# Values of two units in one slot, and an earlier copy of C's row, in a fused decoder block

**Profiler page.** How to read it: one execution, slowest core, us unless ns; L and a number is a source line. 1 busy time by engine, 2 the same in 40 slices (tenths; PEclk the granted TensorE clock), 3 DMA queues, 4 the chain that set the end, 5 groups by cost and what they waited for, 6 DMA issues and landing times. The chain is left out here.

```text
span 1327.8 us, 16178 instructions
## 1 busy us (share of the span) xinstructions
PE 1045.8 (79%) x5469; PEld 574.1 (43%) x5490; DVE 1006.4 (76%) x1006; ACT 746.5 (56%) x1495; POOL 472.7 (36%) x187
## 2 busy tenths in 40 slices
PE   6469887986889799588878967888942278999997
PEld 3135454533445454344555424555421133444443
DVE  2599898567989866798996679889898699544344
ACT  3478686437768754677776267778302143444442
POOL 0035454302555530165454004555565235101010
PEclk9679998997899899889989997999985589999999
DMA  9025554400855460075545206555700510202020
GB/s 305 1 47 109 106 120 94 113 0 16 191 104 103 96 143 2 8 167 105 114 88 127 76 8 147 116 111 104 195 20 32 192 41 0 96 1 95 0 95 32
DMA packets 35241, 116.86 MB, mean 88 GB/s; under 512 B 6352, under 2 KB 7120, under 8 KB 25952
## 3 DMA queue, kind: packets, MB, share of 16 engines
q0 software_dynamic: 9216, 67.11, 25.4%
q1 hardware_dynamic: 25952, 48.80, 10.9%
HBM read 36.21 MB, written 8.39 MB: 34 GB/s over the span
## 5 line engine op out<-in xcount | busy, mean ns | idle before, releaser
L1317 POOL TENSOR_TENSOR ring<-ring,c_sb 128x2048 f32<-128x2048 f32 x44 | 199.5, 4534 | 288.8 <-DVE ring L1097 262.3
L564 PE MATMUL SC<-k_sb,queries 128*128 128x512 f32 (+3 forms) x512 | 189.5, 481 | 25.5 <-ACT queries L806 15.9
L1097 DVE TENSOR_TENSOR_SCAN ring<-dA,ring 128x2048 f32<-128x2048 f32 x44 | 197.1, 4480 | 2.5 <-ACT dA L842 2.5
L842 ACT ACTIVATE dA<-dt,A 128x511 f32<-128x511 f32 x256 | 170.5, 722 | 5.4 <-DVE dA L1178 5.3
L830 ACT ACTIVATE probs<-SC,nmax 128x128 f32<-128x128 f32 (+3 forms) x256 | 132.6, 527 | 42.9 <-DVE nmax L1065 42.7
L604 PE MATMUL AV<-probsT,v_sb 128*64 128x128 f32 x1280 | 103.1, 292 | 60.9 <-DVE heads_out L1079 60.2
L806 ACT ACTIVATE probsT<-TR 128x512 f32<-128x512 f32 (+1 forms) x192 | 100.9, 528 | 70.1 <-PE TR L579 68.6
L1065 DVE TENSOR_REDUCE nmax<-SC 128x2 f32<-128x256 f32 (+3 forms) x128 | 104.3, 815 | 38.2 <-PE SC L566 38.0
L1521 DVE SCALAR_TENSOR_TENSOR hlo<-hid,hscale,hhi 128x512 f16<-128x512 f32 x64 | 68.6, 1080 | 83.8 <-ACT hhi L1580 83.7
L564 PEld LDWEIGHTS SC<-k_sb,queries 128*128 128x128 f32 x512 | 88.6, 208 | 76.1 <-issue 45.4
L579 PE MATMUL TR<-ident,probs 128*128 128x128 f32 x640 | 110.6, 289 | 10.8 <-DVE xs L1049 6.7
(11 more groups left out here) (195 smaller groups left out, 1915.9 us busy)
## 6 DMA issues: line engine op xcount, KB each, us to landing
y<-ring POOLq DMA_DIRECT2D x44, 1024.0 KB, 7.0
y<-padded POOLq DMA_DIRECT2D x20, 1024.0 KB, 7.3
xn<-in_x SPq DMA_DIRECT2D x5, 1024.0 KB, 5.1
zn<-x_scratch SPq DMA_DIRECT2D x5, 1024.0 KB, 7.7
xs<-in_x SPq DMA_DIRECT2D x4, 1024.0 KB, 10.9
queries<-rot SPq DMA_DIRECT2D x64, 64.0 KB, 2.0
x_scratch<-xs SPq DMA_DIRECT2D x4, 1024.0 KB, 5.0
chunk<-in_w_blocks SPq DMA_DIRECT2D x4, 1024.0 KB, 10.0
```

What stands on the lines that cost most here:

```text
L564: mm(o[:, e, 0:keys], q_sb[:, g % 2, 2 * a + e, qt * P:(qt + 1) * P], k_sb[:, g, 0:keys], start=True, stop=False)
L842: last = nc.scalar.activation(dA[s % 2][:, m, 1:S], dt[:, m, 1:S], ACT.Exp, scale=A[:, m, s:s + 1])
L1097: V.tensor_tensor_scan(r, dA[s % 2][:, :, :].rearrange("p m l -> p (m l)"), r, 0.0, ALU.mult, ALU.add)\
L1317: G.tensor_tensor(by_rows(ring[s % 3]), by_rows(ring[s % 3]), c_sb[:, s % 2, :].unsqueeze(1).broadcast_to([P, NI, S]), ALU.mult).then_inc( ...
```

**Starting point.**

| what | value |
|---|---|
| time, median of 3 | 1331.96 us (1328.3 to 1332.53) |
| profiled execution | 1329.63 us, span 1327.8 us |
| PE busy | 1045.8 us, 79% |
| DVE busy | 1006.4 us, 76% |
| ACT busy | 746.5 us, 56% |
| POOL busy | 472.7 us, 36% |

**Reference program.**

```python
# x: (4, 512, 512), four batches of 512 rows
x = x + attention(layernorm(x), ...)       # 16 heads, 4 key/value heads, causal
x = x + state_space(ctx, layernorm(x), ...)
x = x + ffn(layernorm(x), ...)             # weights quantised in blocks of 32

# attention, per head
attn = softmax(where(causal, -inf, q @ k.T / sqrt(128)))
out  = attn @ v                            # v: 512 x 64
# state space, per channel, 16 states n
def step(state, inp):                      # d, u per channel; b, c per state
    d, b, c, u = inp
    state = state * exp(d[..., None] * A) + (d * u)[..., None] * b[:, None, :]
    y = einsum('bdn,bn->bd', state, c)
    return state, y
```

**Modification.** TensorE no longer makes the values product of unit n - 3 in every slot n, behind the first transposes. In even slots it makes those of units n - 4 and n - 3 together, ahead of the transposes; in odd slots it makes none. ScalarE copies the spread row of C in the slot in which TensorE spreads it, behind the copies of the transposed probabilities and ahead of the exponentials; it was the first thing of the slot after.

```diff
@@ TensorE, turn()
                             spread(s).then_inc(b_spread.sem, 1)
+                        if 4 <= n <= UNITS + 2 and n % 2 == 0:
+                            values(i, n - 4)
+                            values(i, n - 3)
                         if 2 <= n <= UNITS + 1:
                             transpose_probs(i, n - 2, (0,))
-                        if 3 <= n <= UNITS + 2:
-                            values(i, n - 3)
                         if scanning:
                             pe.wait_ge(*fed(i, s + 1))
                             spread(NS + s).then_inc(c_spread.sem, 1)
@@ ScalarE, turn()
                         front(i, n, first)
-                        if n - 1 in STEP_AT and STEP_AT[n - 1][1]:
-                            c_copy(i, STEP_AT[n - 1][0])
                         if s >= 0:
                             j = 2 * s + scanning
@@
                         if 2 <= n <= UNITS + 1:
                             probs_evac(i, n - 2)
+                        if scanning:
+                            c_copy(i, s)
                         if 0 <= n < UNITS:
                             exps(i, n)
```

**After the run.** Faster: a run takes 1.3% less time than it did.

The kernel with the change takes 1316.3 us (median of 4, 1311.27 to 1317.11) beside 1332.24 us before. The ratio is 0.9873, with an interval of 0.9836 to 0.9910: faster by 1.3%. The span of the profiled execution is 1314.6 us, 13.2 us shorter.

What follows compares the result with a forecast made beforehand. Inside a batch's 32 units VectorE was taken as the bound where not starved. From 1332 us, 23 us of its waits for scores come off and 8 us for doubled values are added: 1317 us, range 1303 to 1332.

Steps and rivals of the forecast that it cites:

- The step that VectorE's waits for scores are what can be won: Inside a batch's 32 units: VectorE waits 38.0 us for scores, 24 times; some 60%, 23 us, was expected back.
- The step that TensorE's wait for VectorE's read of the values' bank causes these waits: Ahead of the values: TensorE's waits sum to 60.2 us and delay the next scores; nearly all should go with pairing.
- The step that the earlier copy of C's row delays exponentials by at most its 0.6 us and often fills a wait: On ScalarE, ahead of the exponentials: the copy costs them at most 0.6 us and often fills the wait for the maximum.
- The step that the late copy behind the normalisation of 2.93 us makes TensorE's spread and the next row maximum late, for 1.60 us: Once per batch: TensorE's next spread waits 2.96 us for the copy, and the row maximum at 464.85 waits 1.60 us.
- The step that 23 us come back and the doubled block ahead of the transposes costs 8 us: Over four batches: 23 us of VectorE's waits won, 8 us lost to the added values in even slots; 1317 us.
- The count of 8 even slots per batch in which only a feed hides the doubled block: First half of each batch, behind a 2.3 us feed: 32 slots in all at some 0.25 us, 8 us lost.
- The way to the other side: Doubled values delay transposes, evacuations and exponentials in 64 even slots: 35 us lost against 23 won, 1344 us; slower 0.11.

**Why the time came out as predicted, and where the reasons were off.**

The prediction was 1317 us, in a range of 1303 to 1332, and the kernel took 1316.3 us beside 1332.2 us. The main cause of the gain is the pairing of the values products in even slots. With it alone the kernel took 1308.5 us beside 1333.2 us. The copy of C's row, moved with it ahead of the exponentials, gave about 8 us of that back (1316.3 - 1308.5 = 7.8 us, across two sessions). That forecast and time agree within 1 us is luck: the pairing was priced too low, and the copy, which was to add to the gain, took from it. Intervals below are those between the starts of VectorE's scans of two states.

- The step that VectorE's waits for scores are what can be won: right. VectorE's busy time stayed (1006.4 and 1006.3 us). Its waits for scores fell from 38.0 to 26.4 us, by 11.6 us where 23 us were forecast, while the span fell by 13.2 us. With the pairing alone they fell to 21.2 us. The step also said that TensorE's 60.2 us of waits for VectorE's read do not count by themselves; they fell by 47.7 us.
- The step that TensorE's wait for VectorE's read of the values' bank causes these waits: right, and incomplete. Putting back only this wait in the kernel with the pairing alone costs 10.5 us (1319.0 against 1308.5 us). The remaining gain over the kernel before, 13.1 us, is there with the wait in place. In the timeline of the second batch the even unit's 16 matmuls, 1.97 us, no longer stand between the read and the next scores, which gives 1.9 us in one interval; how much of the 13.1 us this is in all was not tried by itself.
- TensorE's clock made this dearer than the durations at full speed say. Right behind the wait of 5.29 us, the stretch from 440.70 to 445.70 of the kernel before had a granted clock of 0.50, the level of 1.2 GHz (the column behind the five busy times), and 16 values matmuls took 1.97 us where they take 1.09 us at 1.00. The Trainium skill, "TensorE: Matmul & The Clock Gate", section "What's actually happening", has these as the two states of the clock gate; the trace agrees (0.50 and 1.00).

```profile
440.70:445.70 5.00, 4.98 (x27) 3.70 (x27) 2.40 (x2) 1.92 (x7) 1.59 (x3) 0.50 0.91 184
```

- The step that the earlier copy of C's row delays exponentials by at most its 0.6 us and often fills a wait: this failed. The copy alone gives 1.0024 (0.9995 to 1.0053), no gain. With the pairing it costs time: in the interval from state 10 to state 11, 9.5 us before, both edits give 10.7 us and the pairing alone 9.5 us, which over four batches is 4.9 us. In the last batch the exponentials began 1.51 us after the scan of state 10 with both edits and 0.16 us after it with the pairing alone, and they release the bank that TensorE's next scores wait for. With both edits, but the copy behind the exponentials of its slot, the kernel took 1304.9 us, the exponentials began at 0.15 us, and the interval is 9.5 us again.
- The step that the late copy behind the normalisation of 2.93 us makes TensorE's spread and the next row maximum late, for 1.60 us: the size was wrong. With the copy moved in that slot alone the kernel took 1335.6 us (1.0014, 0.9998 to 1.0030). In its second batch TensorE then stood 2.90 us at VectorE's read instead, so the wait that was read from the trace had a second one beside it. With the pairing in place, the copy ahead of the normalisation makes the interval from state 13 to 14 shorter by 0.4 to 0.7 us in three batches (10.0 to 9.5 us in the second). Nor is the normalisation needed: in the last batch, which has none, the interval went from 11.0 to 9.4 us with both edits and to 9.5 us with the pairing alone.
- The step that 23 us come back and the doubled block ahead of the transposes costs 8 us: the sum was right because terms were off against each other. The pairing alone gained 24.7 us with its place ahead of the transposes already in it, where 15 us were forecast for both edits. A loss of that kind is in it: in its profiled execution the intervals of states 2 to 3 and 3 to 4 grew by 6.3 us over the four batches. What made them grow was not tried by itself; with both edits and the pair behind the transposes, that of 3 to 4 stays long (12.8 us, 11.8 us before). The further loss of both edits, in the interval of states 10 to 11, does need the pair ahead of the transposes, and also the early copy: in the second batch it is 9.5 us with the pairing alone, 9.7 us with the copy alone, 9.6 us with both edits and the pair behind the transposes, and 10.7 us only with both edits as made. With the pair behind the transposes the kernel took 1310.7 us, 5.6 us less than with both edits as made; the intervals of the two ratios overlap (0.9808 to 0.9872 and 0.9836 to 0.9910).
- The count of 8 even slots per batch in which only a feed hides the doubled block was near in number, but not in place: of the 16 even slots with a pair, 9 hold no scan (4, 6, 16 to 24, 32 and 34), and most of them lie in the second half.
- The way to the other side, with transposes late in all 64 even slots and 1344 us: it did not happen. Of the 15 intervals of the second batch with the pairing alone, five are shorter by 0.5 us or more, and two are longer (by 2.0 and 0.6 us).

Open is how much of the difference between 1308.5 us (pairing alone) and 1304.9 us (pairing, and the copy in its slot behind the exponentials) is real: 0.9810 (0.9785 to 0.9835) and 0.9793 (0.9751 to 0.9836) don't tell them apart. What share of the 24.7 us is the clock's was not tried by itself.

A second half of the values' bank for the next pair was not tried as a way to free the wait. The Trainium skill, "PSUM — Partial Sum Buffer", section "PSUM bank collisions raise a hardware error", says that two engines may not access one bank in the same partition quadrant at once, even at different addresses. No run here shows it.

**What to carry to other kernels.**

When one engine waits in order for another's read of a shared bank, look at what stands between that wait and the work the other engine starves for. Moving the gated product one slot later gained 24.7 us here: 10.5 us by the freed wait, and the rest with the wait in place, at least in part because the product no longer stood ahead of that work. A small copy put ahead of exponentials is not free if a later product waits for the bank that they release; behind them it cost nothing that could be measured here. Before a wait in a trace is priced, ask what the engine meets next: removing one of two waits that lie side by side may only uncover the other.

**What the runs showed of the hardware that was not expected.**

The same wait was followed by different speeds of TensorE, within one execution of one kernel. In the kernel before, TensorE waits 2.65 us for VectorE's read between the scans of states 5 and 6 in every batch. In the first batch the projection behind it took 3.50 us, in the second 1.96 us:

```profile
135.40 0.54 PE L604 MATMUL AV<-probsT,v_sb 128*64 128x128 f32 x4 [2.65 <-DVE heads_out L1079]
135.87 3.50 PE L550 MATMUL SC<-cqT,nope_sb 128*96 128x512 f32 x4
...
375.84 0.44 PE L604 MATMUL AV<-probsT,v_sb 128*64 128x128 f32 x4 [2.65 <-DVE heads_out L1079]
376.21 1.96 PE L550 MATMUL SC<-cqT,nope_sb 128*96 128x512 f32 x4
```

Over the two projections the granted clock was 0.55 and 1.00 (columns: start and end, length, busy time of PE, PEld, DVE, ACT and POOL, granted clock, share and rate of the DMA):

```profile
135.87:139.37 3.50, 3.50 (x6) 1.46 (x6) 2.17 (x1) 1.02 (x4) 3.50 (x1) 0.55 0.23 62
376.21:378.17 1.96, 1.96 (x7) 0.92 (x6) 1.96 (x2) 1.02 (x4) 1.96 (x1) 1.00 0.44 123
```

The interval of the scans is 11.3 us in the first batch and 9.6 us in the second. So 1.7 us of a batch can come and go with no edit at all, and an interval that grows by this much after an edit has to be looked for in the other batches of the kernel before.

After a wait of 2.90 us, in the second batch of the kernel with the copy moved in one slot, the stretch behind had a granted clock of 0.60:

```profile
461.00:465.30 4.30, 4.23 (x14) 2.01 (x14) 2.99 (x2) 3.67 (x9) 4.30 (x1) 0.60 0.61 122
```

With the copy moved in all slots, the same wait was 1.32 us long and the stretch behind it ran at full clock:

```profile
460.30:463.00 2.70, 2.69 (x16) 1.24 (x16) 2.70 (x2) 2.70 (x5) 2.70 (x1) 1.00 0.85 173
```

The interval of states 13 to 14 was 11.1 us in the first and 9.2 us in the second. So the price of a wait was not in proportion to its length.
